# A four-layer graph network: the softmax over sources without loops, and the last layer's gathers by pair into fixed slots

### What does this kernel compute?

```python
# layer 0: softmax of the edge weights over the edges that share a SOURCE, then a weighted sum
e = beta[0] * edge_weight
seg_max = segment_max(e, src, n)
ex = exp(e - seg_max[src])
seg_sum = segment_sum(ex, src, n)
p = ex / seg_sum[src]
msg = norm_h[src] * p[:, None]
h = segment_sum(msg, dst, n)
out0 = (1.0 + eps[0]) * feat + h
...
# layer 3: each edge takes the row of its source under its relation (16 relations)
h_rel = einsum('ni,rih->rnh', node_feats, rel_weights)
msg = h_rel[edge_types, src]
msg_sum = segment_sum(msg, dst, n)
cnt = segment_sum(ones(n_edges), dst, n)
out3 = tanh(msg_sum / maximum(cnt, 1.0) + node_feats @ w_lin + b_lin)
```

### What does the change do?

In the softmax stage the hardware loops of SyncE, VectorE, ScalarE and TensorE become 98 blocks written out, with constants in the waits and addresses; what the loops prepared beyond the last block is left out. In the last layer a gather is issued for every pair (806) by a new index table `rel_pair`, in place of one for every chunk (782) by `rel_col`; pair j lies in slot j % 64, and TensorE's slot arithmetic and GpSimd's extra lag are gone. The setup fills the new table with a transpose of the pair records in place of one of the chunk records.

```diff
@@ setup
+                step(v.tensor_copy(m.rel_pair[:, cols], q[:, 3, :]))
                 v.tensor_scalar(m.ev_pair[:, cols], q[:, 2, :], m.beta[:, 0:1], None, ALU.mult).then_inc(taken, 1)
...
-                step(v.tensor_copy(m.ev_col[:, cols], psum[:, 1, 1, :]))
-                v.tensor_copy(m.rel_col[:, cols], psum[:, 1, 2, :]).then_inc(taken, 1)
+                v.tensor_copy(m.ev_col[:, cols], psum[:, 1, 1, :]).then_inc(taken, 1)
...
-                for k in range(3):
+                for k in range(4):
                     last = nc.tensor.transpose(psum[:, 0, k, :], rec_pair[:, b, k * P:(k + 1) * P], m.ident[:, :])
...
-                nc.tensor.transpose(psum[:, 1, 2, :], rec[:, b, 3, :], m.ident[:, :]).then_inc(turned, 1)
@@ source_softmax, SyncE
-            load(0, 0)
-            load(1, 1)
-            sp.wait_ge(laid, 1)
-            load(2, 0)
-            with loop(sp, blocks // 2) as i:
-                for b in range(2):
-                    blk = i * 2 + b
-                    sp.wait_ge(laid, blk + 2)
-                    sp.nop(nofuse=True)
-                    load(blk + 3, 1 - b)
+            for n in range(blocks):
+                if n >= 2:
+                    sp.wait_ge(laid, n - 1)
+                load(n, n % 2)
@@ source_softmax, VectorE
-            with loop(dve, blocks // 2) as i:
-                for b in range(2):
-                    blk = i * 2 + b
+            for blk in range(blocks):
+                b = blk % 2
...
+                if blk + 2 < blocks:
                     begin(blk + 2, b)
+                if blk + 1 < blocks:
                     complete(blk + 1, 1 - b)
...
@@ source_softmax, ScalarE
-            with loop(act, blocks // 2) as i:
-                for b in range(2):
-                    blk = i * 2 + b
-                    weigh(blk + 2, b)
-                    act.wait_ge(gap2, blk + 1)
-                    act.nop(nofuse=True)
...
+            for blk in range(blocks):
+                if blk + 2 < blocks:
+                    weigh(blk + 2, blk % 2)
+                act.wait_ge(gap2, blk + 1)
...
@@ source_softmax, TensorE
-            pe.wait_ge(exp1, 1)
-            lay(0, 96)
-            move(0, 0)
-            with loop(pe, blocks // 2) as i:
-                for b in range(2):
-                    blk = i * 2 + b
-                    pe.wait_ge(exp1, blk + 2)
-                    lay(1 - b, (i + b) * 48 + 96)
-                    move(blk + 1, 1 - b)
+            for n in range(blocks):
+                pe.wait_ge(exp1, n + 1)
+                if n + 2 < blocks:
+                    lay(n % 2, 48 * ((n + 2) // 2 + 1))
+                move(n, n % 2)
@@ relation_sum
-            for q, cs in enumerate(loads):
+            for q, js in enumerate(groups):
                 if q >= AHEAD:
-                    pool.wait_ge(summed, min(q - AHEAD + lag, len(groups)))
-                for c in cs:
-                    pool.indirect_dma_start(ring[:, c % SLOTS, :], None, m.rel_dram[:, :],
-                                            bass.IndirectOffsetOnAxis(ap=m.rel_col[:, c:c + 1], axis=0)).then_inc(fetched[q % AHEAD], 16)
+                    pool.wait_ge(summed, q - AHEAD + 1)
+                for j in js:
+                    pool.indirect_dma_start(ring[:, j % SLOTS, :], None, m.rel_dram[:, :],
+                                            bass.IndirectOffsetOnAxis(ap=m.rel_pair[:, j:j + 1], axis=0)).then_inc(fetched[q % AHEAD], 16)
...
-                if gi < len(loads):
-                    pe.wait_ge(fetched[gi % AHEAD], 16 * len(loads[gi]) * (gi // AHEAD + 1) if len(loads[gi]) == G else 16 * (G * (gi // AHEAD) + len(loads[gi])))
+                pe.wait_ge(fetched[gi % AHEAD], 16 * (G * (gi // AHEAD) + len(js)))
                 pe.wait_ge(hot, gi + 1)
                 for k, j in enumerate(js):
                     col = tile_times(pe, word, k, D)
-                    slot = pe.snap(((SLOTS + j % SLOTS) * D - col) & ((SLOTS - 1) * D), min_val=0, max_val=(SLOTS - 1) * D)
-                    rows = ring[:, :, :].rearrange("p u f -> p (u f)")[:, at(slot, D)]
-                    last = nc.tensor.matmul(total[:, at(col, D)], onehot[:, j % U, :], rows, start=False, stop=False, skip_group_check=True)
+                    last = nc.tensor.matmul(total[:, at(col, D)], onehot[:, j % U, :], ring[:, j % SLOTS, :], start=False, stop=False, skip_group_check=True)
```

More of the change, by code:

```diff
@@ L106, in at @@
     return bass.ds(i, n)
[L109 to L115, removed]
 def setup(nc, a, m):
@@ L295, in _ @@
                 nc.tensor.transpose(psum[:, 1, 0, :], rec[:, b, 0, :], m.ident[:, :])
-                nc.tensor.transpose(psum[:, 1, 1, :], ev[:, b, :], m.ident[:, :])
-                nc.tensor.transpose(psum[:, 1, 2, :], rec[:, b, 3, :], m.ident[:, :]).then_inc(turned, 1)
+                nc.tensor.transpose(psum[:, 1, 1, :], ev[:, b, :], m.ident[:, :]).then_inc(turned, 1)
 def source_softmax(nc, m):
@@ L312, in source_softmax @@
     blocks += blocks % 2
-    assert (blocks + 3) * B <= NPP
+    assert blocks * B <= NPP
     W2 = 2 * NT
@@ L425, in _ @@
             begin(1, 1)
-            with loop(dve, blocks // 2) as i:
-                for b in range(2):
-                    blk = i * 2 + b
-                    step = Chain(dve, d_, blk * K + 1)
-                    got = psum[:, b, :, :]
+            for blk in range(blocks):
+                b = blk % 2
+                step = Chain(dve, d_, blk * K + 1)
+                got = psum[:, b, :, :]
+                if blk + 2 < blocks:
                     begin(blk + 2, b)
+                if blk + 1 < blocks:
@@ L432, in _ @@
                     complete(blk + 1, 1 - b)
[L434 to L438, removed]
@@ L439, in _ @@
-                    v.tensor_tensor(gap[:, 0:B, :], chunk_max[:, :, :], mid(new_max[:, :], B), ALU.subtract)
-                    v.tensor_tensor(gap[:, B, :], m.seg_max[:, :], new_max[:, :], ALU.subtract).then_inc(gap2, 1)
-                    place(blk + 2, b)
[L442 to L445, removed]
@@ L446, in _ @@
-                    step(v.tensor_tensor(m.seg_sum[:, :], m.seg_sum[:, :], shrink[:, B, :], ALU.mult))
-                    step(v.tensor_tensor(m.seg_sum[:, :], m.seg_sum[:, :], block_sum[:, :], ALU.add))
-                    assert step.n == K
+                dve.wait_ge(summed, blk + 1)
+                step(v.tensor_scalar(chunk_max[:, :, :], got[:, :, W2:W2 + NT], 1.0, -1.0, ALU.min, ALU.add))
+                step(v.scalar_tensor_tensor(chunk_max[:, :, :], chunk_max[:, :, :], BIG, got[:, :, NT:W2], ALU.mult, ALU.add))
@@ new lines, in _ @@
+                step(v.tensor_reduce(block_max[:, :], chunk_max[:, :, :].rearrange("p u h -> p h u"), AX.X, ALU.max))
+                step(v.tensor_tensor(new_max[:, :], m.seg_max[:, :], block_max[:, :], ALU.max))
+                v.tensor_tensor(gap[:, 0:B, :], chunk_max[:, :, :], mid(new_max[:, :], B), ALU.subtract)
+                v.tensor_tensor(gap[:, B, :], m.seg_max[:, :], new_max[:, :], ALU.subtract).then_inc(gap2, 1)
+                if blk + 2 < blocks:
+                    place(blk + 2, b)
@@ new lines, in _ @@
+                dve.wait_ge(exp2, blk + 1)
+                step(v.tensor_copy(m.seg_max[:, :], new_max[:, :]))
+                step(v.tensor_tensor(scaled[:, :, :], shrink[:, 0:B, :], got[:, :, 0:NT], ALU.mult))
+                step(v.tensor_reduce(block_sum[:, :], scaled[:, :, :].rearrange("p u h -> p h u"), AX.X, ALU.add))
+                step(v.tensor_tensor(m.seg_sum[:, :], m.seg_sum[:, :], shrink[:, B, :], ALU.mult))
+                step(v.tensor_tensor(m.seg_sum[:, :], m.seg_sum[:, :], block_sum[:, :], ALU.add))
@@ L449, in _ @@
+                assert step.n == K
             step = Chain(dve, e_)
@@ L513, in _ @@
             weigh(1, 1)
-            with loop(act, blocks // 2) as i:
-                for b in range(2):
-                    blk = i * 2 + b
-                    weigh(blk + 2, b)
-                    act.wait_ge(gap2, blk + 1)
-                    act.nop(nofuse=True)
-                    nc.scalar.activation(shrink[:, :, :], gap[:, :, :], ACT.Exp).then_inc(exp2, 1)
+            for blk in range(blocks):
+                if blk + 2 < blocks:
+                    weigh(blk + 2, blk % 2)
+                act.wait_ge(gap2, blk + 1)
+                nc.scalar.activation(shrink[:, :, :], gap[:, :, :], ACT.Exp).then_inc(exp2, 1)
             act.wait_ge(var_ready, 1)
@@ L1016, in relation_sum @@
     groups = [range(j, min(j + G, NPAIRS)) for j in range(0, NPAIRS, G)]
-    loads = [range(c, min(c + G, NC_)) for c in range(0, NC_, G)]
-    lag = -(-(NT - 1 + G) // G)
     with phase(nc) as (sb, ps, sem, block_):
@@ L1721, in gnn_kernel @@
         m.dinv, m.cnt_inv, m.deg, m.cnt = (sb(n, [P, NT]) for n in ("dinv", "cnt_inv", "deg", "cnt"))
-        m.rel_col, m.loc_pair = sb("rel_col", [P, NPP], I32), sb("loc_pair", [P, NPP])
```

(1 more changed line is left out.)

### Where does the old version spend its time?

The page is one execution under the profiler, slowest core; times in us unless marked ns, Lnnn a source line. Parts: engine busy times, 40 slices in busy tenths (PEclk is TensorE's granted clock), DMA queues, the critical chain, the costliest instruction groups (busy, mean ns, idle before and its releaser), DMA issues. The chain is left out here.

```text
span 7020.6 us, 70861 instructions
## 1 busy us (share of the span) xinstructions
PE 4939.0 (70%) x18760; PEld 3067.2 (44%) x18760; DVE 4836.6 (69%) x6777; ACT 1574.4 (22%) x2964; POOL 2604.9 (37%) x2433
## 2 busy tenths in 40 slices
PE   2777773278888887987868697786876886555555
PEld 1255552145555555883222287322223442433333
DVE  7699999767777776998989989898992002111112
ACT  0044441033333102223434310343431003000000
POOL 0177777788888871000000000000000000677775
PEclk9999999999999997559989965898998998555555
DMA  2000003343433212541101166110115665122221
GB/s 76 7 9 8 9 8 80 86 138 129 137 124 129 77 44 66 156 145 47 56 33 61 38 169 179 46 56 33 59 44 201 259 243 154 51 53 53 53 53 45
DMA packets 412972, 599.05 MB, mean 85 GB/s; under 512 B 85413, under 2 KB 307011, under 8 KB 402955
## 3 DMA queue, kind: packets, MB, share of 16 engines
q1 hardware_dynamic: 334882, 487.35, 21.6%
q0 software_dynamic: 77808, 107.93, 6.2%
HBM read 454.24 MB, written 140.87 MB: 85 GB/s over the span
## 5 line engine op out<-in xcount | busy, mean ns | idle before, releaser
L1034 POOL DMA_INDIRECT ring<-rel_dram,rel_col x782 | 741.7, 948 | 3548.2 <-SPq L71 3310.2
L945 PE MATMUL total<-to,from 128*128 128x256 f32 x2816 | 858.4, 422 | 228.1 <-issue 138.0
L790 POOL DMA_INDIRECT cells_dram<-rec,place x816 | 831.1, 1019 | 451.6 <-issue 241.5
L1503 PE MATMUL sums<-acc,hw 128*64 128x400 f32 x2144 | 784.0, 513 | 205.9 <-DVE acc L1481 205.9
L1068 PE MATMUL total<-ring,onehot 128*128 x1612 | 542.7, 498 | 451.7 <-DMA ring<-rel_dram,rel_col 444.7
L842 POOL DMA_INDIRECT ring<-l_dram,src_pair x600 | 752.0, 1253 | 182.9 <-issue 182.6
L1045 DVE TENSOR_SCALAR onehot<-iota,loc_pair 128x128 f32<-128x128 f32 x806 | 177.6, 286 | 813.8 <-PE total L1068 813.8
L945 PEld LDWEIGHTS total<-to,from 128*128 128x128 f32 x2816 | 470.6, 196 | 568.8 <-issue 539.4
L1068 PEld LDWEIGHTS total<-ring,onehot 128*128 128x128 f32 x1612 | 402.6, 310 | 592.3 <-issue 525.3
L1503 PEld LDWEIGHTS sums<-acc,hw 128*64 128x64 f32 x2144 | 275.0, 138 | 710.9 <-DVE acc L1481 386.3
L545 PE MATMUL node<-moved,onehot 128*128 128x75 f32 x1584 | 365.8, 426 | 220.8 <-DVE moved L419 220.8
(11 more groups left out here) (384 smaller groups left out, 7992.2 us busy)
## 6 DMA issues: line engine op xcount, KB each, us to landing
strip<-ac_dram SPq DMA_DIRECT2D x75, 1600.0 KB, 7.2
ac_dram<-stage SPq DMA_DIRECT2D x125, 640.0 KB, 3.5
count<-ac_dram SPq DMA_DIRECT2D x100, 800.0 KB, 4.3
h<-ac_dram SPq DMA_DIRECT2D x26, 1600.0 KB, 8.3
acc<-ac_dram SPq DMA_DIRECT2D x24, 1600.0 KB, 9.1
lo_row<-lo_dram SPq DMA_DIRECT2D x102, 256.0 KB, 3.5
rel_dram<-rows SPq DMA_DIRECT2D x25, 1024.0 KB, 5.4
mask_dram<-mask SPq DMA_DIRECT2D x25, 800.0 KB, 4.7
```

Of the source, the lines that this page charges most:

```text
L790: pool.indirect_dma_start(m.cells_dram[:, :], bass.IndirectOffsetOnAxis(ap=m.place[:, j:j + 1], axis=0), m.rec[:, j, :], None, bounds_chec ...
L945: nc.tensor.matmul(spots[:, at(spot), :].rearrange("p o n -> p (o n)"), from_[:, n % 2, u, :], to[:, n % 2, u, :, :].rearrange("p k d -> p ...
L1034: pool.indirect_dma_start(ring[:, c % SLOTS, :], None, m.rel_dram[:, :], bass.IndirectOffsetOnAxis(ap=m.rel_col[:, c:c + 1], axis=0)).then ...
L1503: last = nc.tensor.matmul(psum[base:base + 2 * HC, bank + q, 0:PIECE], hw[:, t, k, :], p[i % 3][:, piece], start=t == 0, stop=t == NT - 1)
```

### How long did it take before?

| what | value |
|---|---|
| time, median of 3 runs | 7027.97 us (7027.8 to 7029.89) |
| the profiled execution | 7022.09 us, its span 7020.6 us |
| busy share of the span | TensorE 70%, VectorE 69%, GpSimd 37%, ScalarE 22% |
| softmax stage, from first to last scatter | 315.0 to 1393.4 us |
| in 500 to 800 us of it | VectorE busy 273.2 us, TensorE 212.1, GpSimd 229.6 (232 scatters) |
| last layer's gathers, first to last | 5981.7 to 6960.5 us |
| in 5985 to 6960 us | GpSimd busy 737.9 us, TensorE 525.6, VectorE 171.4; granted TensorE clock 0.50 |

### What was expected?

The prediction took GpSimd's back-to-back indirect DMAs to bound both changed stages. It summed 7028 us before, +13.1 in the last stage and -1 in the softmax stage to 7040 us, likely between 7027 and 7052.

### What happened to the run time?

Slower: a run takes 1.3% more time than it did.

The changed kernel takes 7119.74 us (median of 6 runs), the kernel before 7027.89 us beside it: slower by 91.9 us, a ratio of 1.0132 (95% interval 1.0119 to 1.0145).

A forecast was written before the change was run, and what follows sets the result against it.

The forecast's parts named there:

- The engine that sets the end: Softmax stage and last stage: GpSimd sets the end of both, because it issues one indirect DMA after another.
- The step that failed: Softmax stage: VectorE done some 25 us earlier leaves some 20 more of the 816 scatters undisturbed, -1 us.
- the written-out code's fetches: Softmax stage: unrolled instruction streams, fetched beside GpSimd's transfers, could stretch the scatters by a few us.
- The rival on the fast side: Softmax stage: loops stretch scatters by 38 us; half given back, -19 us, 7022 us; faster by over 0.2%: chance 0.10.
- The last layer: Last stage: 24 more gathers at 1.253 us, 30.1 us, less a shorter tail: closing matmuls at 6995.4, +13.1 us.
- dropping the register arithmetic: Last stage: TensorE's arithmetic that picks a ring slot goes, worth nothing while gathers run.
- The setup: Setup: one transpose and one copy swapped between two groups, costing nothing.

### Why was the prediction wrong?

It forecast 7040 us with a range of 7027 to 7052; 7119.74 us were measured.

**The engine that sets the end: right.** GpSimd's indirect DMAs set the end of both changed stages, the softmax and the last layer's sum. In the softmax stage the last scatter started at 1393.4 us before and at 1471.9 after, 42 and 169 us after VectorE's last instruction.

**The step that failed:** "a VectorE that is done some 25 us earlier leaves some 20 more scatters undisturbed, -1 us". VectorE was done 49 us earlier (1302.5 us against 1351.7), and the scatters took 75 us longer. The step took the disturbance as a mean that goes with the time for which VectorE works. It is an event with a sharp condition: a scatter that begins early enough under VectorE's one-hot operation (128x1024, two SBUF inputs, 1.22 us, once in each block of 8 chunks) isn't done before 0.84 us after that operation's end. After a hit the scatters start from a fixed place relative to the block, so the next block repeats it.

**The main cause of the measured time is this rhythm.** The loops put pauses into VectorE's block. With them two blocks took 15.55 us and held 12 scatters, with one lost stretch of 0.25 us. Written out, a block takes 7.33 us and holds 5 scatters, one of them stretched from 0.97 to 1.83 us. Under the operation 97 scatters lose 83 us where 52 lost 15 before, which is 68 of the 75 us. The other 7 come in the main with the same rhythm: one scatter in each written-out block begins under a smaller operation, `moved<-hi,ex` (128x200, 0.36 us), and takes 1.06 us, 8 us in all, which did not happen before. The mean scatter went from 1019 to 1110 ns, and the stage from 1078.4 to 1153.6 us between its first and last scatter. The runs: with VectorE's loop alone written out the kernel took 7107.8 us (+79). With 0.2 us of idle work added to each of VectorE's written-out blocks it took 7078.9 us, and a scatter was caught in every other block; with 0.4 us it took 7039.6 us, and next to none was caught. Without the one-hot operation in 96 of the 98 blocks, all else as changed, it took 7037.0 us.

**The range and the rivals.** The prediction named the written-out code's fetches as a way to a few us more. The whole loss comes with VectorE's loop alone, and goes with one VectorE operation or with a longer block, in kernels whose streams are all written out. Nor is it how busy VectorE is: with the 0.4 us added it was as busy (285.2 of 300 us against 285.9). The rival on the fast side, that the loops themselves stretch the scatters, had it the other way round: the loops' pauses were what let a sixth scatter into the block. The trace of before would have told, scatter by scatter: the mean of 1019 ns against 972 for an undisturbed scatter came mostly from some 70 scatters of 1.2 us and six from 2.0 to 4.9 us, the longest of them under VectorE's operations over 128x3200 elements behind the last block, and not from 816 slightly slower ones.

**The last layer: right, slightly over.** The prediction had 24 more gathers less a shorter tail, +13.1 us at the closing matmuls. From the first gather on they came 10.9 us later (94.5 later in all, less 83.6 at the first gather): gathers at 1.251 us (1007.0 us between the first and the last of 806) for 1.253, matmuls 3.36 us after the last gather for 3.7. The closing matmuls then took 8.60 us instead of 6.99, at a granted clock of 0.71 (7077 to 7085 us) instead of 0.93 (6983 to 6989), so the stage gave +12.5 us. The end of the sum:

```profile
7072.40 0.94 POOL L1011 DMA_INDIRECT ring<-rel_dram,rel_pair  x1 [0.30 <-issue]
...
7075.76 1.22 PE L1042 MATMUL total<-ring,onehot 128*128 128x128 f32 x4 [1.08 <-DMA ring<-rel_dram,rel_pair]
...
7076.77 8.60 PE L1045 MATMUL total<-zeros 128*128 128x512 f32 x14
```

4.37 us pass from the last gather to the closing matmuls, where 21.8 us passed before, and TensorE waited 588.5 us for rows, where it waited 444.7: dropping the register arithmetic gave only waiting while gathers ran, as predicted.

**The setup: small but not nothing.** The prediction took the swap of one transpose and one copy for free; the setup gave +3.3 us. TensorE and VectorE alternate there over two PSUM halves. Before, VectorE had three copies from the second half to cover the first half's transposes; now it has two, and the first half has four transposes:

```profile
85.71 1.11 PE L282 MATMUL tp<-ident,rec_pair 128*128 128x128 f32 x4 [2.51 <-DVE ev_pair L265]
85.89 0.29 DVE L268 COPY ev_col<-tp 128x128 f32<-128x128 f32 x1
...
86.86 0.29 DVE L261 CAST src_pair<-tp 128x128 int32<-128x128 f32 x1 [0.68 <-PE tp L282]
```

VectorE waits 0.68 us in each round, and a round takes 2.86 us (85.71 to 88.57) instead of 2.33. TensorE begins the seventh and last at 100.01 instead of 96.89 us, 3.1 us later. With the last layer and the setup changed alone the kernel took 7042.9 us, +14.0 for both.

**What stays open.** 5.1 us of the difference between the two profiled executions lie in stages that the change doesn't touch. In the medians (91.9 us against 96.1 of span) most of them are not there. These stages took between 4588.3 us (before) and 4597.2 us in the seven kernels that were profiled, with the same code in all, so 5.1 us (4593.5 after) lie within what varies there. Why the hold-up ends 0.84 us after VectorE's operation, and not with it, was not tested.

### What carries over to other kernels?

Where GpSimd issues indirect DMAs back to back beside a repeating block on VectorE, look at the durations of the DMAs one by one, not at the mean. If a few are stretched, find the VectorE operation under which they begin, and compare the block's period with a whole number of DMAs. A faster VectorE that isn't on the path can then cost time, and 0.4 us of idle work per block can give 80 us back. The surer cure is to take away the operation that holds GpSimd up: the kernel that leaves it out was 83 us faster, though it was only a probe, since the result needs the operation; no way of doing its work otherwise was tried. And a transfer by pair instead of by chunk is paid at the issue rate of the engine that issues it, here 1.25 us each.

### What did the runs show of the hardware?

- What decides whether VectorE's 1.22 us one-hot operation holds up a scatter issued by GpSimd is where the scatter begins. Begun 0.24 us after the operation's start it took 1.82 us, begun 0.84 us after it 1.22 us, and both ended 0.84 us after the operation's end. Begun 0.05 or 0.14 us before the start it took 0.97 us. Begun 1.14 us after the start it took 0.97 us too, but it ends later than 0.84 us after the operation even so.
- Shorter operations of VectorE do the same: 94 scatters that began under the 0.36 us `moved<-hi,ex` took 1.06 us after the change, and with 0.4 us of work added 94 that began as the 0.21 us copy `moved<-hi` did took 1.04 us. Both kinds ended some 0.84 us after the operation. The one-input reductions `mx<-alike` (1.22 us, from PSUM) and `total<-x` (3.49 us, from SBUF) held nothing up: 98 scatters under the first took 972 ns in the mean, and under the second a scatter begun 0.10 us after its start took 0.97 us, where one begun 0.18 us after the start of the 3.49 us `h<-x,total` took 4.15 us.
- The hold-up repeats itself block after block, and how often it strikes depends on how the block's period and the scatters fit together: written-out blocks of 7.33, 7.50 and 7.74 us gave scatter means of 1110, 1057 and 1010 ns, the loop's blocks of 7.78 us in the mean 1019, and blocks of 6.77 us without the operation 1007.
- The same VectorE operations took 7.33 us a block written out and 7.78 us in the hardware loop: the pauses of the loop and of its waits cost 0.45 us a block, and here they were worth having.
